# Experts of a batch begin in slot 44 of 46, and the step plan around them is set anew

### What is the reference?

```python
x = x + ln(attn(ln(x)))      # 16 heads of width 8, softmax(q k / sqrt(8) - slope_h |i - j|) v, slope_h = 0.5**h
x = x + ln(lora_moe(ln(x)))  # x @ base_w.T + b + 2 * sum_e gating_e (x @ lora_A) @ lora_B[e], 8 softmax gates
x = x + ln(wkv(ln(x)))       # k, v, r of mixed rows; scan over the 512 rows: num/den; sigmoid(r) * wkv @ Wo.T
x = x + ln(moe(ln(x)))       # 8 experts, relu(x @ W1[e] + b1) @ W2[e] + b2, 512 hidden, the 2 best gates kept,
                             # mean over experts
```

### What was edited?

MOE_AT goes from 46 to 44, so the experts of each batch stand two slots earlier in the plan. The maxima rotate over four banks until slot 41, not 44. The places of all chain steps (for the batches 0, 1, 7 and for the rest), of the preparation, of the loads of the score stacks, and of the steps of the fill (building batch 0's stacks, folding the centring into the experts' first weights, tables) are new; the last step of a chain, share_t, stands 1.9 to 2.6 slots earlier for batches 0, 7 and 2 to 6 (41.3 to 42.15 in place of 43.74 to 44) and 0.1 earlier for batch 1. No instruction is added, removed or changed in shape.

```diff
-MOE_AT = 46
+MOE_AT = 44
...
 PREPARE_OF = {
...
     1: [
-        (-38.8, "load_x"), (-16.05, "stats_a"), (-14.3, "norm_a"), (-13.6, "ht_a"), (-12.31, "q_mm"), (-12.3, "k_mm"),
-        (-11.87, "split_rest"), (-11.75, "split_mid"), (-10.76, "split_low"), (-10.4, "store_parts"), (-8.53, "v_mm"),
+        (-35.7, "load_x"), (-20.95, "stats_a"), (-15.65, "norm_a"), (-13.9, "ht_a"), (-13.82, "q_mm"),
+        (-12.71, "k_mm"), (-12.08, "split_rest"), (-11.95, "split_mid"), (-11.12, "split_low"),
+        (-10.7, "store_parts"), (-9.67, "v_mm"), (20, "load_skip")],
...
 CHAIN_OF = {
     0: [
-        (23.55, "heads_all"), (24.1, "attn_mm"), (24.25, "res_a"), (24.5, "stats_b"), (25.5, "norm_b"),
-        (26.55, "lora_t"), (26.85, "route"), (27.2, "outer"), (28.2, "outer_t"), (29.35, "lora_mm"),
...
-        (38.33, "stats_co"), (39.54, "res_c"), (39.99, "stats_d"), (40.88, "norm_d"), (40.94, "moe_t"),
-        (41.82, "gate"), (42.34, "share"), (44, "share_t")],
+        (24.16, "heads_all"), (24.48, "attn_mm"), (24.96, "res_a"), (25.37, "stats_b"), (26.63, "norm_b"),
+        (26.98, "lora_t"), (27.19, "route"), (27.24, "outer"), (28.15, "outer_t"), (28.28, "lora_mm"),
...
+        (39.04, "stats_co"), (39.48, "res_c"), (39.83, "stats_d"), (40.19, "norm_d"), (40.91, "moe_t"),
+        (41.32, "gate"), (41.61, "share"), (42.15, "share_t")],
...
-    (MOE_AT + 16.36, "expert_sum"), (MOE_AT + 17.3, "yt"), (MOE_AT + 17.5, "stats_do"), (MOE_AT + 18.5, "res_d")]
+    (MOE_AT + 16.36, "expert_sum"), (MOE_AT + 16.9, "yt"), (MOE_AT + 17.55, "stats_do"), (MOE_AT + 18.5, "res_d")]
...
 BUILDS_AT = [
-    -10.8, -10.2, -8.25, -7.45, -4.12, -3.18, -3.16, -3.04, 0.03, 0.73, 0.86, 1.98, 2.2, 2.67, 3.59, 3.61]
-FOLDS_AT = [1, 3.4, 3.95, 5.12, 5.69, 6.36, 9.55, 10.37]
+    -11.25, -11.15, -9.8, -9.15, -8.98, -8.9, -6.78, -6.25, -4.35, -2.96, -0.4, 0.77, 0.89, 1.05, 1.09, 2.17]
+FOLDS_AT = [3.7, 3.75, 5.52, 6.99, 7.34, 8.88, 11.34, 12.39]
...
-WIDE_SLOTS = 44
+WIDE_SLOTS = 41
...
         for g in range(GROUPS):
-            add(base + HG * g + 4.24, "max_t", b, g)
+            add(base + HG * g + 4.69, "max_t", b, g)
...
-            add(max(block_at(b, 0) - 1.15, first - 4.65), "share_row", b, e)
-            add(first - (1.65 if e > 0 else 1.15), "x_share", b, e)
+            add(max(block_at(b, 0) - 0.9, first - 4.4), "share_row", b, e)
+            add(first - (1.15 if e > 0 else 0.65), "x_share", b, e)
```

More of the change, by code:

```diff
@@ L59 @@
 LAG = 6
-MOE_AT = 46
+MOE_AT = 44
 ROW_RING = 3
 PREPARE = [
-    (-18.95, "load_x"), (-17.27, "stats_a"), (-16.39, "norm_a"), (-15.19, "ht_a"), (-13.78, "q_mm"), (-13.34, "k_mm"),
-    (-13.07, "split_rest"), (-12.33, "split_mid"), (-11.37, "split_low"), (-10.17, "store_parts"), (-9.12, "v_mm"),
+    (-21.65, "load_x"), (-20.12, "stats_a"), (-17.29, "norm_a"), (-15.94, "ht_a"), (-13.73, "q_mm"), (-13.05, "k_mm"),
+    (-12.82, "split_rest"), (-11.72, "split_mid"), (-11.53, "split_low"), (-10.44, "store_parts"), (-6.93, "v_mm"),
     (20, "load_skip")]
@@ L76 @@
+    2: [
+        (-24.8, "load_x"), (-21.9, "stats_a"), (-19.5, "norm_a"), (-18.6, "ht_a"), (-14.41, "q_mm"), (-12.66, "k_mm"),
+        (-12.34, "split_rest"), (-11.66, "split_mid"), (-9.98, "split_low"), (-9.95, "store_parts"), (-6.16, "v_mm"),
         (20, "load_skip")],
[L77 to L80, removed]
@@ L81 @@
-    3: [
-        (-25.5, "load_x"), (-22.66, "stats_a"), (-21.39, "norm_a"), (-20.7, "ht_a"), (-17.81, "q_mm"),
-        (-17.44, "k_mm"), (-14.41, "split_rest"), (-13.88, "split_mid"), (-11.94, "split_low"),
-        (-11.13, "store_parts"), (-5.62, "v_mm"), (20, "load_skip")],
-    4: [
-        (-27.05, "load_x"), (-21.75, "stats_a"), (-17.35, "norm_a"), (-17.11, "ht_a"), (-16.72, "q_mm"),
-        (-14.76, "k_mm"), (-14.68, "split_rest"), (-13.45, "split_mid"), (-12.82, "split_low"),
-        (-10.29, "store_parts"), (-5.86, "v_mm"), (20, "load_skip")]}
+    3: [
+        (-30.25, "load_x"), (-28.01, "stats_a"), (-25.09, "norm_a"), (-20.6, "ht_a"), (-18.06, "q_mm"),
+        (-17.49, "k_mm"), (-16.18, "split_rest"), (-14.08, "split_mid"), (-12.34, "split_low"),
+        (-12.21, "store_parts"), (-4.72, "v_mm"), (20, "load_skip")],
@@ L89 @@
+    4: [
+        (-27.3, "load_x"), (-21.58, "stats_a"), (-20.51, "norm_a"), (-18.75, "ht_a"), (-18.45, "q_mm"),
+        (-17.48, "k_mm"), (-17.38, "split_rest"), (-16.7, "split_mid"), (-16.1, "split_low"), (-13.69, "store_parts"),
+        (-4.15, "v_mm"), (20, "load_skip")]}
 CHAIN = [
-    (23.8, "heads_all"), (24.55, "attn_mm"), (25.05, "res_a"), (25.3, "stats_b"), (25.85, "norm_b"),
-    (26.45, "lora_t"), (27.2, "route"), (27.65, "outer"), (27.9, "outer_t"), (28.95, "lora_mm"), (28.99, "stats_bo"),
@@ L92 @@
[L92 to L95, removed]
+    (23.77, "heads_all"), (24.46, "attn_mm"), (24.94, "res_a"), (25.05, "stats_b"), (25.67, "norm_b"),
@@ new lines @@
+    (26.18, "lora_t"), (26.43, "route"), (27.01, "outer"), (27.02, "outer_t"), (27.67, "lora_mm"),
+    (28.36, "stats_bo"), (28.75, "res_b"), (28.91, "stats_c"), (29.84, "norm_c"), (30.54, "wkv_t"), (31.66, "delta"),
+    (32.64, "mix_k"), (32.88, "wkv_k"), (32.95, "mix_v"), (33.26, "wkv_v"), (33.69, "mix_r"), (33.87, "wkv_r"),
+    (34.64, "wkv_num"), (35.08, "wkv_gate"), (35.54, "wkv_mul"), (35.77, "wkv_out"), (36.17, "stats_co"),
+    (36.24, "res_c"), (37.4, "stats_d"), (37.84, "norm_d"), (38.49, "moe_t"), (38.96, "gate"), (39.42, "share"),
@@ L96 @@
+    (41.64, "share_t")]
 CHAIN_OF = {
     0: [
-        (23.55, "heads_all"), (24.1, "attn_mm"), (24.25, "res_a"), (24.5, "stats_b"), (25.5, "norm_b"),
-        (26.55, "lora_t"), (26.85, "route"), (27.2, "outer"), (28.2, "outer_t"), (29.35, "lora_mm"),
-        (29.6, "stats_bo"), (30.25, "res_b"), (30.8, "stats_c"), (32.05, "norm_c"), (32.45, "wkv_t"),
-        (32.55, "delta"), (33.19, "mix_k"), (33.24, "wkv_k"), (33.59, "mix_v"), (34.29, "wkv_v"), (34.79, "mix_r"),
-        (35.24, "wkv_r"), (35.54, "wkv_num"), (36.23, "wkv_gate"), (36.78, "wkv_mul"), (38.18, "wkv_out"),
@@ L103 @@
-        (38.33, "stats_co"), (39.54, "res_c"), (39.99, "stats_d"), (40.88, "norm_d"), (40.94, "moe_t"),
-        (41.82, "gate"), (42.34, "share"), (44, "share_t")],
-    1: [
[L106 to L112, removed]
@@ L113 @@
-    7: [
[L114 to L119, removed]
+        (24.16, "heads_all"), (24.48, "attn_mm"), (24.96, "res_a"), (25.37, "stats_b"), (26.63, "norm_b"),
@@ new lines @@
+        (26.98, "lora_t"), (27.19, "route"), (27.24, "outer"), (28.15, "outer_t"), (28.28, "lora_mm"),
+        (28.5, "stats_bo"), (28.75, "res_b"), (29.88, "stats_c"), (31.3, "norm_c"), (31.84, "wkv_t"),
+        (31.93, "delta"), (32.93, "mix_k"), (33.59, "wkv_k"), (33.65, "mix_v"), (34.25, "wkv_v"), (34.53, "mix_r"),
+        (35.12, "wkv_r"), (35.14, "wkv_num"), (36.3, "wkv_gate"), (37.14, "wkv_mul"), (38.28, "wkv_out"),
+        (39.04, "stats_co"), (39.48, "res_c"), (39.83, "stats_d"), (40.19, "norm_d"), (40.91, "moe_t"),
@@ new lines @@
+        (41.32, "gate"), (41.61, "share"), (42.15, "share_t")],
+    1: [
+        (24.09, "heads_all"), (24.17, "attn_mm"), (24.64, "res_a"), (24.64, "stats_b"), (25.17, "norm_b"),
+        (25.67, "lora_t"), (27.03, "route"), (28.02, "outer"), (28.06, "outer_t"), (28.87, "lora_mm"),
+        (29.52, "stats_bo"), (30.28, "res_b"), (32.08, "stats_c"), (33.65, "norm_c"), (34.22, "wkv_t"),
+        (34.38, "delta"), (34.68, "mix_k"), (34.94, "wkv_k"), (35.29, "mix_v"), (35.71, "wkv_v"), (35.83, "mix_r"),
+        (36.23, "wkv_r"), (36.47, "wkv_num"), (36.79, "wkv_gate"), (37.35, "wkv_mul"), (38.54, "wkv_out"),
+        (38.54, "stats_co"), (39.27, "res_c"), (39.95, "stats_d"), (41.04, "norm_d"), (41.2, "moe_t"),
+        (41.92, "gate"), (41.94, "share"), (42.64, "share_t")],
@@ new lines @@
+    7: [
+        (23.89, "heads_all"), (24.42, "attn_mm"), (25.72, "res_a"), (26.62, "stats_b"), (26.64, "norm_b"),
+        (27.45, "lora_t"), (27.45, "route"), (27.5, "outer"), (29.36, "outer_t"), (29.83, "lora_mm"),
+        (30.84, "stats_bo"), (31.98, "res_b"), (32.23, "stats_c"), (32.72, "norm_c"), (33.41, "wkv_t"),
+        (33.75, "delta"), (34.16, "mix_k"), (34.16, "wkv_k"), (34.37, "mix_v"), (34.65, "wkv_v"), (35.27, "mix_r"),
+        (35.82, "wkv_r"), (36.24, "wkv_num"), (36.44, "wkv_gate"), (36.54, "wkv_mul"), (37.48, "wkv_out"),
+        (37.75, "stats_co"), (38.55, "res_c"), (39.14, "stats_d"), (40.03, "norm_d"), (40.49, "moe_t"),
+        (40.5, "gate"), (40.99, "share"), (41.3, "share_t")]}
@@ L125 @@
     1: [
-        -9.5, -8.7, -5.61, -5.53, -5.33, -5.04, -4.52, -3.95, -3.83, -3.83, -1.61, -0.35],
+        -9.85, -9.71, -8.42, -7.54, -5.8, -4.44, -3.98, -3.63, -3.41, -2.95, -2.61, -1.95],
     2: [
-        -8.2, -6.46, -6.31, -6.27, -6.07, -5.17, -4.76, -4.72, -3.06, -2.5, -2.26, -1.12],
+        -9.7, -9.7, -8.24, -6.09, -2.81, -2.05, -2, -1.73, -0.54, -0.28, 0.19, 0.34],
     3: [
```

(20 more changed lines are left out.)

### What did one profiled run look like?

How to read it: one execution, slowest core, us unless ns; L and a number is a source line. 1 busy time by engine, 2 the same in 40 slices (tenths; PEclk the granted TensorE clock), 3 DMA queues, 4 the chain that set the end, 5 groups by cost and what they waited for, 6 DMA issues and landing times.

```text
span 1024.8 us, 13728 instructions
## 1 busy us (share of the span) xinstructions
PE 954.7 (93%) x4111; PEld 357.1 (35%) x4113; DVE 609.1 (59%) x2060; ACT 585.5 (57%) x1140; POOL 476.5 (46%) x873
## 2 busy tenths in 40 slices
PE   6887978778999999999999999999999999999996
PEld 2221232233334333433334333343334334544443
DVE  2368888995577567666676657756766534244100
ACT  4366766566656466665656565655565565444332
POOL 5034656563645365446454465536444544242210
PEclk8799998899999999999999999999999999999998
DMA  2212321021120210201131111210100120110200
GB/s 60 96 43 83 95 60 34 19 70 59 32 71 14 82 44 21 63 33 51 42 84 32 53 43 40 61 46 22 31 22 2 42 53 11 42 52 1 71 23 10
DMA packets 42304, 46.45 MB, mean 45 GB/s; under 512 B 7803, under 2 KB 31598, under 8 KB 40878
## 3 DMA queue, kind: packets, MB, share of 16 engines
q1 hardware_dynamic: 42230, 45.57, 15.7%
HBM read 37.40 MB, written 7.73 MB: 44 GB/s over the span
## 4 chain that ended last, share of the span: by engine, by line
PE 70%; DVE 13%; SPq 5%; issue 4%; DMA 4%; POOL 3%; ACT 2%; POOLq 0%; DVEq 0%; ACTq 0%
PE ps L850 66%; DVE biased L1180 6%; DMA x_row<-shares 2%; PE ps L861 2%; SPq L552 2%; DVE x_res L1147 1%; SPq L487 1%; POOL x_share L678 1%; DMA x_in<-in_x 1%; DVE den L1280 1%; DMA q_stack<-max_parts 1%; PE ps L980 1%; DVE den L1278 0%; POOL rstd_bo L610 0%; ACT probs L764 0%
## 5 line engine op out<-in xcount | busy, mean ns | idle before, releaser
L1180 DVE CUSTOM_DVE_ANT_0 biased<-ps,band 128x512 bf16<-128x512 f32 x512 | 328.7, 682 | 153.0 <-PE ps L850 152.8
L667 POOL TENSOR_TENSOR probs<-probs,near 128x128 f32<-128x128 f32 x512 | 240.1, 478 | 280.6 <-ACT probs L764 273.8
L764 ACT ACTIVATE probs<-ps 128x512 f32<-128x512 f32 x512 | 277.5, 596 | 37.7 <-PE ps L850 35.4
L820 ACT ACTIVATE hidden<-ps 128x512 f32<-128x512 f32 x256 | 152.7, 596 | 254.5 <-PE ps L850 254.2
L850 PE MATMUL ps<-hidden,w 128*128 128x512 f32 x512 | 274.9, 619 | 0.0
L850 PE MATMUL ps<-x_share,w 128*128 128x512 f32 x512 | 263.0, 595 | 2.7 <-issue 2.4
L850 PE MATMUL ps<-k_stack,q_stack 60*128 60x512 bf16 x512 | 163.3, 394 | 17.5 <-DVE maxima L1180 16.8
L850 PE MATMUL ps<-q_stack,k_stack 62*128 62x512 bf16 x512 | 161.3, 391 | 6.8 <-DMA q_stack<-max_parts 3.4
L850 PE MATMUL ps<-probs,v_aug 128*18 128x512 f32 x1024 | 139.3, 617 | 0.2
L850 PEld LDWEIGHTS ps<-x_share,w 128*128 128x128 f32 x512 | 95.1, 191 | 113.2 <-issue 109.5
L678 POOL TENSOR_TENSOR x_share<-x_row,h_t_d 128x512 f32<-128x512 f32 x64 | 84.6, 1323 | 92.6 <-DMA x_row<-shares 49.7
(11 more groups left out here) (234 smaller groups left out, 938.8 us busy)
## 6 DMA issues: line engine op xcount, KB each, us to landing
x_row<-shares SPq DMA_DIRECT2D x64, 256.0 KB, 3.8
qk_parts_dram<-qk_parts SPq DMA_DIRECT2D x84, 64.0 KB
q_stack<-qk_parts_dram SPq DMA_DIRECT2D x42, 128.0 KB
k_stack<-qk_parts_dram SPq DMA_DIRECT2D x42, 128.0 KB
w<-in_w SPq DMA_DIRECT2D x16, 256.0 KB, 3.7
x_in<-in_x SPq DMA_DIRECT2D x8, 256.0 KB, 4.2
q_stack<-max_parts SPq DMA_DIRECT2D x128, 2.0 KB
x_attn<-in_x SPq DMA_DIRECT2D x8, 256.0 KB, 4.7
```

Source lines behind the costliest of these rows:

```text
L667: pool.tensor_tensor(block_, block_, near[:, head(g, r), :], ALU.mult).then_inc(S["near_done"], 1)
L764: act.activation(probs[:, step % 2, r, :], ps[:, BANK_EXP[v % 2], :], ACT.Exp, scale=SLOPES[head(step // NT, r)]).then_inc(S["exp_done"], 1)
L820: act.activation(hidden[:, n % 2, :], ps[:, bank_of_block(k), :], ACT.Relu).then_inc(S["hidden_s"], 1)
L1180: dve.tensor_tensor_reduce(biased[:, u % 4, :], ps[:, bank_of_max(UNITS * b + u), :], band[:, (NT - 1 - i) * P:(NT - 1 - i) * P + SEQ], 1. ...
```

### How long did it take before?

| | before |
|---|---|
| median of 3 runs | 1023.71 us (1022.85 to 1024.48) |
| the profiled execution's own time / its span | 1026.61 us / 1024.8 us |
| TensorE (PE) busy | 954.7 us, 93% |
| VectorE (DVE) / ScalarE (ACT) / GpSimd (POOL) busy | 609.1 / 585.5 / 476.5 us |
| mean granted clock of TensorE | 0.974 |
| first product of the experts starts | 242.3 us |
| TensorE's share of the chain that ended last | 70%; DVE 13% |

### What happened to the run time?

New time over old: 1.0067, so slower.

The kernel after the change took 1031.68 us (median of 4 runs, 1030.74 to 1032.11), the kernel before beside it 1023.62 us: a ratio of 1.0067, 95% interval 1.0047 to 1.0086, slower. The two profiled executions have spans of 1029.5 and 1024.8 us, 4.7 us apart. What follows takes these 4.7 us apart piece by piece, and uses ratios of repeated runs to compare kernels. The medians are 8.1 us apart: the profiled execution of the kernel before took 1026.61 us, above all of its repeated runs (1022.85 to 1024.48), so some 3.4 us of the 8.1 are in no trace. Each ratio under the experiments is to repeated runs of the kernel before beside them, whose median was 1026.2 to 1027.2 us there.

A forecast was written before the change was run, and what follows sets the result against it. VectorE was taken as the limit between 175 and 225 us, before the experts' start, and TensorE after it; 1023.7 us less 3.4 us gained plus 0.7 us cost gave 1021.0 us, range 1015.0 to 1027.0.

The forecast's parts named there:

- TensorE sets the time behind the start: After the experts' start TensorE was taken as the limit, busy 97 of 100 us at full clock.
- 7.2 us of attention's products go behind the start: Behind the experts' start: two slots' attention products, 3.6 us a slot, move there as TensorE work, 7.2 us.
- the price of two slots ahead of the start: Ahead of the experts' start: at 5.07 us a slot, two slots less bring it 10.1 us forward.
- pure gain: Ahead of the experts' start: 3.4 of the 10.1 us are TensorE's idle time and low clock, and are gained.
- the 6.7 us that were to come back behind it: Behind the experts' start: the rest of the 10.1 us, 6.7 us, returns as TensorE work.
- the 0.7 us for all that the new order costs ahead of the start: Ahead of the experts' start: earlier two-bank maxima and fitting the first chain two slots sooner cost 0.7 us together.
- The new order of the fill: In the fill: its new order could not be priced and only widened the range.
- The prediction's case for the other side: Up to the start VectorE alone paces: 6.0 us off, 7.2 us moved behind, 2 us waits: 1027 us; slower given 0.23.

### Why was the prediction wrong?

The change starts the experts of each batch in slot 44 in place of 46 and sorts the steps around them anew; 1021.0 us was forecast, faster, and it took 1031.68 us against 1023.62 us, a ratio of 1.0067 (1.0047 to 1.0086).

The main cause: the experts' start did not come forward, and two slots of attention went behind it. Taking the two slots out did shorten the way to the start, by 6.1 us from slot 36 on (51.9 to 45.8), where 10.1 were forecast. But the new order lost 6.7 us ahead of slot 36: slot 28 began 3.4 us later, and the slots 28 to 35 took 3.3 us longer. So the start stands at 242.9 us, where it stood at 242.3 us, and behind it TensorE, the limit there, has 770.7 us of work, where it had 763.4 us. The span of the profiled executions grew by 4.7 us: 0.6 ahead of the start, and 4.1 behind it.

- That TensorE sets the time behind the start held: it is busy 770.7 of 786.1 us, at a mean granted clock of 1.00.
- That 7.2 us of attention's products go behind the start held as well: 7.4 us more of TensorE's busy time are found there. They made that part only 4.1 us longer, since the kernel after leaves TensorE 3 us less idle time in it.
- One step that failed is the price of two slots ahead of the start: 10.1 us, from 52 us for ten and a quarter slots, of which 3.4 us were to be pure gain. Such a mean pace per slot holds the end of batch 0's chain, the head of batch 1's and the preparation of the batches 3 and 4 too, and these stay when slots go. Only eight maxima leave, 6.0 us of VectorE's work, and 6.1 us came off. With the move made and every place that could stay left alone, the same stretch became 5.9 us shorter. Of the gain 6.1 - 4.1 = 2.0 us are left. That this is no further from 3.4 is luck: the 10.1 us off the front and the 6.7 us that were to come back behind it were both too large.
- The step that failed by more is the 0.7 us for all that the new order costs ahead of the start, given to narrower maxima and a denser chain. It cost 6.7 us in the traces. The two banks for the maxima from slot 41 cost nothing that was found: with four banks until slot 44 the kernel took 1031.3 us, ratio 1.0052 (1.0035 to 1.0070). The loads of batch 2 were in no term: eight of the twelve stand behind a transfer of maxima in SyncE's queue, the last lands 11.5 us after its issue, and slot 32 waits for it. With their places put back alone, the slots 28 to 35 took 36.4 us in place of 39.6, and the kernel 1028.4 us, ratio 1.0021 (1.0009 to 1.0033). The new order of the fill was left out of the sum as not to be priced; what made slot 28 late lies ahead of it and was not tested.
- ScalarE's normalisation before the experts of batch 0 stands ahead of four exponentials and stops ScalarE for 4.3 us. With loads and banks put back the ratio is 1.0027 (1.0010 to 1.0043), with this step behind the exponentials as well 1.0002 (0.9986 to 1.0019), and the two are not apart.
- The prediction's case for the other side had the mechanism: VectorE sets the pace ahead of the start, 6.0 us come off there, some 7 us go behind, and the denser order costs in waits. It allowed 2 us for the waits, which was too little, and its 1027 us was short of what was measured. That VectorE sets the pace near the start is shown by the eight maxima, and by leaving one reciprocal (2.8 us of work) out of batch 0's chain: the slots in which it stood became 3.1 us shorter, and the time fell by 0.50%. This case got 0.23 of the chance and should have had more, as 6.0 against 7.2 us was there to be read in the profile before.
- That a step in front of its operands holds all that stands behind it shows in ScalarE's rows: two exponentials of slot 40 start at 222.25 us, only when that normalisation, begun at 220.69 us after the wait of 4.3 us, has run. The Trainium skill, page "PSUM — Partial Sum Buffer", section "Engine vs sequencer instructions", says that the queues of ScalarE, VectorE and GpSimd are strict FIFO; the trace agrees.
- The granted clock of TensorE fell to 0.78 from slot 36 to the start (0.90 in the last 51.9 us of before): it stood at the lower level behind stretches in which TensorE waited. The Trainium skill, page "TensorE: Matmul & The Clock Gate", section "Part 1: The HAM clock gate", says that a gate sets the clock to 2.4 or 1.2 GHz by how busy TensorE has been; the rows agree with the two levels. The clock is not the main cause: in the run with the normalisation moved it was 0.88 there, against 0.77 in the run beside it, and the start came only 0.8 us forward.

What stays open: what makes slot 28 late. It began at 154.1 and 156.4 us in the two executions with the old fill and preparation, and at 156.9 to 162.6 us in the eight with the new ones, and no run took these apart. Open are also the 3.4 us between the medians that the traces do not show, and why the old places of batch 0's chain do worse (1.0078) among the new neighbours.

The new places were not idle in their effect: experts from slot 44 with the old places gave 1.0154, with 10.8 us of TensorE's waits for the gates' shares, and the new places with experts from slot 46 gave 1.0314. They fit the move behind the start, and lose its gain ahead of it.

### What carries over to other kernels?

When a stage is cut short, don't price it by its mean time per step: ask which work leaves the limiting engine's queue, and what must still be done before the stage can end. Weigh that against what moves behind the stage, on the engine that is the limit there; here 6.1 us off the front against 7.4 us of work behind it. Give a new order of the steps a price of its own; here it was larger than the gain. In a plan that sorts the queues of all engines, a step put right behind the one it waits for, or a load put behind a wait that it doesn't need, stops everything behind it.

### What did the runs show of the hardware?

- TensorE's granted clock was still 0.50 from 225 to 232 us in the kernel after while TensorE was busy 6.6 us of 7, with products of attention and of the gates and with transposes; before it, from 218 to 225 us, TensorE had been busy 2.8 us of 7. Back at 1.00 it was in the stretch 239 to 246 us.
- The same plan does not take the same time. The slots 24 to 27 took 21.0 us at a granted clock of 0.92 in the kernel after, and 23.4 us at 0.78 in the kernel that differs from it only from slot 41 on:

```profile
136.50:157.50 21.00, 16.66 (x103) 6.50 (x101) 16.57 (x63) 12.22 (x27) 9.89 (x22) 0.92 0.12 31
133.60:157.00 23.40, 18.89 (x103) 7.56 (x101) 16.59 (x64) 12.54 (x27) 9.91 (x22) 0.78 0.10 27
```

- One execution differs from another by up to 5.6 us at slot 24 (133.6 to 139.2 us in kernels whose plans differ up to there only in the loads of batch 2). Repeated runs of one kernel spread over 5.0 us (1026.76 to 1031.75 us with the loads and the banks put back) to 9.7 us (1021.09 to 1030.83 us with the reciprocal left out too). So a part worth 3 us is best read in the few slots where the plans differ, and one worth 1 us was not told from chance there either.
- Eight loads of 128 KB issued within 5 us (165.1 to 169.6 us) were still landing at 180.4 us, while from 169.5 to 180 us the core's 16 DMA engines were busy 12% on average and moved 48 GB/s.
